# Moving the stage between attention and feed-forward into the attention loop

**Trace summary.** How to read it: one execution, slowest core, us unless ns; L and a number is a source line. 1 busy time by engine, 2 the same in 40 slices (tenths; PEclk the granted TensorE clock), 3 DMA queues, 4 the chain that set the end, 5 groups by cost and what they waited for, 6 DMA issues and landing times.

```text
span 717.1 us, 18514 instructions
## 1 busy us (share of the span) xinstructions
PE 632.2 (88%) x5110; PEld 452.2 (63%) x5111; DVE 397.9 (55%) x926; ACT 331.6 (46%) x556; POOL 293.3 (41%) x294
## 2 busy tenths in 40 slices
PE   0583799999992599989999999999999999999991
PEld 0573699999992475656666665565655656566551
DVE  5887478888774876986666443333333333333330
ACT  0464344444441796545555334444444444444440
POOL 9200024444446400077778713343434434334342
PEclk9987799999996558999999999999999999999997
DMA  7898233333330101367665338988888888888883
GB/s 227 255 327 230 78 92 91 91 91 91 91 105 1 61 1 54 134 209 243 235 239 210 138 101 130 143 135 135 133 140 137 132 140 140 137 135 137 134 121 43
DMA packets 205643, 98.02 MB, mean 137 GB/s; under 512 B 130496, under 2 KB 198336, under 8 KB 205616
## 3 DMA queue, kind: packets, MB, share of 16 engines
q1 hardware_dynamic: 163936, 68.07, 39.1%
q0 software_dynamic: 14064, 20.45, 15.5%
q10 hardware_dynamic: 27616, 9.17, 5.1%
HBM read 36.30 MB, written 33.42 MB: 97 GB/s over the span
## 4 chain that ended last, share of the span: by engine, by line
PE 73%; DMA 13%; DVE 6%; issue 3%; POOL 2%; ACT 1%; POOLq 0%; SPq 0%; DVEq 0%; ACTq 0%
PE ps L1303 30%; PE ps L1311 15%; PE ps L1222 11%; DMA out_dram<-y,slot_meta 9%; PE ps L1257 3%; DMA xs<-in_x_dram 3%; PE ps L1198 2%; PE ps L1193 2%; PE ps L1328 2%; PE ps L1159 2%; PE ps L1207 2%; DMA qk_split<-split 1%; PE ps L1195 1%; PE ps L1143 1%; PE ps L1208 1%
## 5 line engine op out<-in xcount | busy, mean ns | idle before, releaser
L1303 PE MATMUL ps<-w,slot_xt 128*128 x852 | 195.3, 379 | 0.1
L545 POOL DMA_INDIRECT out_dram<-y,slot_meta x71 | 110.9, 1562 | 184.9 <-DMA out_dram<-y,slot_meta 138.4
L1073 DVE TENSOR_TENSOR hid<-act_g,ps 128x512 f32<-128x512 f32 x103 | 70.7, 686 | 134.6 <-PE ps L1303 122.5
L1303 PEld LDWEIGHTS ps<-w,slot_xt 128*128 128x128 f16 x852 | 83.3, 98 | 86.0 <-issue 0.6
L1311 PE MATMUL ps<-w,stage 128*128 x852 | 104.7, 273 | 2.8 <-DMA stage<-stage 2.8
L523 POOL DMA_INDIRECT slots<-xr,slot_i x64 | 74.9, 1170 | 77.3 <-DVE slot_i L1031 58.1
L1311 PEld LDWEIGHTS ps<-w,stage 128*128 128x128 f16 x852 | 83.0, 98 | 28.1 <-issue 4.2
L1222 PE MATMUL ps<-v_ext,cmat 128*128 (+1 forms) x768 | 94.5, 275 | 0.5 <-DVE hbuf L877 0.5
L715 ACT ACTIVATE stage<-hid 128x512 f16<-128x512 f32 x71 | 44.7, 630 | 102.5 <-DVE hid L1073 102.5
L1222 PEld LDWEIGHTS ps<-v_ext,cmat 128*128 128x128 f32 x768 | 90.7, 192 | 0.6 <-issue 0.6
L1303 PE MATMUL ps<-w,xt 128*128 128x512 f16 x384 | 89.9, 385 | 0.7 <-ACT xt L662 0.7
(11 more groups left out here) (198 smaller groups left out, 854.8 us busy)
## 6 DMA issues: line engine op xcount, KB each, us to landing
stage<-in_L_ffn_ew_dram SPq DMA_DIRECT2D x24, 512.0 KB, 3.6
qk_split<-split ACTq DMA_DIRECT2D x16, 512.0 KB, 5.0
qs<-qk_split SPq DMA_DIRECT2D x48, 128.0 KB
ks<-qk_split SPq DMA_DIRECT2D x48, 128.0 KB
xs<-in_x_dram SPq DMA_DIRECT2D x16, 256.0 KB, 3.8
c_raw<-in_ctx_dram SPq DMA_DIRECT2D x16, 256.0 KB, 5.4
out_dram<-y SPq DMA_DIRECT2D x32, 128.0 KB, 2.6
stage<-in_L_ffn_sw_dram SPq DMA_DIRECT2D x3, 512.0 KB, 3.6
```

Of the source, the lines that this page charges most:

```text
L545: nc.gpsimd.indirect_dma_start(out=out, out_offset=bass.IndirectOffsetOnAxis(ap=slot_meta[:, u, E:E + 1], axis=0), in_=y[:, u % 2], in_off ...
L1073: nc.vector.tensor_tensor(hid[:], act_g[:], ps[:, 2 + p], ALU.mult).then_inc(hid_ready, 1)
L1303: last = nc.tensor.matmul(ps[:, 2 * m + p], x_t[:, D * a + P * c:D * a + P * (c + 1)], w, start=k == 0, stop=k == len(terms) - 1)
```

**Timings so far.**

- median of 3 runs: 720.1 us (720.07 to 722.51)
- the profiled execution: 719.19 us, span 717.1 us
- mean granted clock of TensorE: 0.939
- TensorE busy: 632.2 us (88%)
- VectorE, ScalarE, GpSimd busy: 397.9, 331.6, 293.3 us

**Task.**

```python
# attention, for each batch and head (q from layernorm(x), k = v = context)
cs = jnp.cumsum(log_sigmoid(fg), axis=1)
log_D = where(tril, cs[:, :, None] - cs[:, None, :], -inf) + ig[:, None, :]
D_mat = exp(log_D - max_log_D)
C = einsum('hsd,htd->hst', qh, kh) / sqrt(DH) * D_mat
normalizer = maximum(abs(C.sum(-1, keepdims=True)), exp(-max_log_D))
h = einsum('hst,htd->hsd', C / (normalizer + EPS), vh)      # then a layernorm over D, times ln_scale
x = x + tanh(g_xattn) * h
# feed-forward on xn = layernorm(x)
gate_out = xn @ gate_w
top_v, top_i = top_k(gate_out, 2)                            # softmax of the two gives w
swiglu = lambda x, w1, w2, w3: (silu(x @ w1) * (x @ w2)) @ w3
out = sum_e swiglu(xn, ew1[e], ew2[e], ew3[e]) * w[..., e] + swiglu(xn, sw1, sw2, sw3)
x = x + tanh(g_ffn) * out
```

**Patch.**

- Normalising, splitting and logits of a batch are done in the attention loop: statistics 3, rows 4, logits 6 batches behind (`LAG`). ScalarE normalises, GpSimd makes the low part, and DMA transposes turn the rows in place of TensorE. Logits of the last 6 batches stand between the first shared steps.
- A shared step takes half the hidden width of two tiles with the weights stationary, so the hidden part comes out turned already; its rows are turned by DMA. TensorE's turns are gone. The shared weights have a place of their own and are split in the attention loop.
- The two choices are made in two parts (24 and 8 tiles) between shared steps; routing is spread over steps 2 to 12.
- All slots are filled in advance with the empty row by plain DMA from ScalarE's queue: 24 tiles at the end of the preparation, 4 tiles in each of 12 batches of the loop. The 15 fills after the scatter are gone.
- The mixing products stream 46 columns of the values in place of 33.

The core of the diff:

```diff
-    HSIDE = TPB * (NH // 2) * (DH + 1)
+    CW = 46
+    HSIDE = TPB * (NH // 2) * CW
-    PADS = E + NT - TOP * TT
+    FILL = 4
+    FILL_FIRST = 24
+    LOGITS = 3 * P
+    LAG = 6
...
 # sync
+            def turn_rows(b, u):
+                sp.wait_ge(row_lo, b + 1)
+                if not isinstance(b, int) or b > 1:
+                    sp.wait_ge(logits_done, TPB * (b - 1))
+                sp.sem_inc(turn_order, 1)
+                for t in range(TPB):
+                    sp.dma_start_transpose(slot_xt[:, 2 * u + t], ...
+            def load_and_turn(b, u, i):
+                load_heads(b, u, i)
+                turn_rows(b - LAG, (u - LAG) % 2)
...
 # gpsimd
+            def row_low(b, slot):
+                pool.wait_ge(row_hi, b + 1)
+                rows = xr[:, at(TPB * b, TPB)]
+                nc.gpsimd.tensor_tensor(rows[:, :, D:2 * D], xn[:, slot], rows[:, :, 0:D], ALU.subtract).then_inc(row_lo, 1)
+            def finish(b, u, i):
+                if within(b, 2, B):
+                    scale(b - 2, u)
+                    residual(b - 2, u)
+                if within(b, 3, B):
+                    x1_factors(b - 3, 1 - u)
+                if within(b, 4, B):
+                    row_low(b - 4, u)
...
 # scalar
+            def fill_slots(first, count):
+                act.dma_start(slots_k[:, at(first, count)],
+                              pad_row[:].unsqueeze(1).broadcast_to([P, count, ROW // 2])).then_inc(slots_filled, 16)
+            for k in range(4):
+                fill_slots(FILL_FIRST // 4 * k, FILL_FIRST // 4)
...
             def decays_and_normal(b, u, i):
                 for pair in range(NH // 2):
                     decays(NH // 2 * b + pair, pair % 2)
+                    if pair == 1 and within(b, 4, B):
+                        normal_rows(b - 4, u)
                     if pair == 2 and within(b, 2, B):
                         normal_heads(b - 2, u)
+                if not isinstance(b, int) or 2 <= b < B - 2:
+                    fill_slots(FILL * b + (FILL_FIRST - 2 * FILL), FILL)
...
 # vector
+            mix_and_finish(B, 0, 0)
+            mix_and_finish(B + 1, 1, 0)
+            read_logits(EARLY_TILES)
+            shared_step(0, 0, 0)
+            shared_step(1, 1, 0)
+            mix_and_finish(B + 2, 0, 0)
+            dve.wait_ge(lg_read, 1)
+            first_choice(EARLY_TILES)
+            shared_step(2, 2, 0)
+            second_choice(EARLY_TILES)
+            shared_step(3, 3, 0)
+            shared_step(4, 0, 1)
+            shared_step(5, 1, 1, late_choices)
+            shared_step(6, 2, 1, routing_ranks)
+            shared_step(7, 3, 1, expert_starts)
+            shared_step(8, 0, 2, both_slots)
+            shared_step(9, 1, 2, softmax_weights)
+            shared_step(10, 2, 2, expert_weights)
+            shared_step(11, 3, 2, tile_experts)
+            shared_step(12, 0, 3, tile_borders)
...
 # tensor
-                                v_ext[:, at(TPB * b + kt), h, :].rearrange("p o e -> p (o e)"),
+                                v_flat[:, at(NH * VW * TPB * b + (NH * VW * kt + VW * h), CW)],
...
+            def late_logits(b):
+                if b == B - LAG:
+                    pe.wait_ge(h_read, 2 * B)
+                for t in range(TPB):
+                    logits(b, b % 2, b // 2, t)
+            def up_pair(n, p, q, w):
+                wait_from(pe, hid_ready, n - 1)
+                for m, done in ((0, up1), (1, up2)):
+                    for jj in range(2):
+                        j = 2 * p + jj
+                        terms = [(c, a, g) for c in range(C) for a, g in ((0, 0), (1, 0), (0, 1))]
+                        for k, (c, a, g) in enumerate(terms):
+                            last = nc.tensor.matmul(ps[:, 2 * m + p, S * jj:S * (jj + 1)],
+                                                    w[m][:, g, HID * c + P * j:HID * c + P * (j + 1)],
+                                                    xt[:, 2 * q:2 * q + 2, C * a + c],
+                                                    start=k == 0, stop=k == len(terms) - 1)
+                    last.then_inc(done, 1)
+            def shared_step(n, u, i):
+                m, p, q = 2 * i + u // 2, u % 2, u // 2
+                if not isinstance(n, int) or n > 1:
+                    if p == 0:
+                        wait_from(pe, y_ready, m - 2)
+                    down_pair(n - 2, p, 5 - q, sw)
+                if p == 0:
+                    for t in range(TPB):
+                        pe.wait_ge(xt_in[2 * q + t], 16 * i + 16)
+                up_pair(n, p, q, sw)
```

More of the change, by code:

```diff
@@ L16 @@
+import math
 from contextlib import ExitStack
@@ L211, in flamingo_block @@
         hid = sb("hid", [P, HID], F32)
-        hid_t = sb("hid_t", [P, 2, HID], F16)
+        hid_t = sb("hid_t", [P, 2, 2, HID], F16)
         y = sb("y", [P, 2, D], F32)
[L215 to L245, removed]
@@ L372, in shared_turn @@
[L372 to L383, removed]
@@ new lines, in turn_pair @@
+            def turn_pair(m, q, last_use=None):
+                if not isinstance(m, int) or m > 1:
+                    sp.wait_ge(up2, 2 * m - 2)
+                    sp.sem_inc(turn_order, 1)
+                for t in range(TPB):
+                    sp.dma_start_transpose(xt[:, 2 * q + t],
+                                           xr[:, at(TPB * m + t), 0:2 * D].rearrange("p o d -> p (o d)")
+                                           ).then_inc(xt_in[2 * q + t], 16)
+            for b in range(2, 6):
+                load_heads(b, b % 2, b // 2)
@@ new lines, in load_and_turn @@
+            def load_and_turn(b, u, i):
+                load_heads(b, u, i)
+                turn_rows(b - LAG, (u - LAG) % 2)
+            for b in range(6, 8):
+                load_and_turn(b, b % 2, b // 2)
+            looped(sp, 2, 8, B - 2, load_and_turn)
+            for b in range(B - 2, B):
+                load_and_turn(b, b % 2, b // 2)
+            for m in range(2):
+                turn_pair(m, m)
+            for b in range(B - 6, B - 2):
+                turn_rows(b, b % 2)
+            turn_pair(2, 0)
@@ new lines, in _, with store_shared, next_piece @@
+            turn_rows(B - 2, 0)
+            turn_pair(3, 1)
+            turn_rows(B - 1, 1)
+            def store_shared(m):
+                sp.wait_ge(y_ready, m + 1)
+                sp.dma_start(out_v[:, at(TPB * m, TPB)], y[:]).then_inc(y_out, 16)
+            def next_piece(k):
+                sp.wait_ge(piece_lo, k - 1)
+                load_piece(sp, expert_piece((k - 3) // 3, (k - 3) % 3), k % 2)
+            for n in range(4, TT):
+                if n % 2 == 0:
+                    store_shared(n // 2 - 2)
+                if n == 5:
+                    next_piece(5)
+                    next_piece(6)
+                if 10 <= n < PIECES + 3:
+                    next_piece(n - 3)
+                if n % 2 == 1 and 3 < n // 2 + 2 < B:
+                    turn_pair(n // 2 + 2, n // 2 % 2)
@@ L404, in _ @@
                 load_rows(k, k, 0)
-            for n in (TT - 2, TT - 1):
-                store_shared(n, n % 2)
+            store_shared(B - 2)
             def turn_and_load(k, u, i):
@@ L474, in scale, with residual @@
                 nc.gpsimd.tensor_tensor(h_shift[:, slot], h_shift[:, slot], h_scale[:, slot], ALU.mult).then_inc(h_rstd, 1)
-            def residual(b):
-                h_n, x_n = (a[:, at(TPB * b, TPB)] for a in (hbuf, xs))
+            def residual(b, slot):
+                h_n, x_n = hbuf[:, slot], xs[:, at(TPB * b, TPB)]
                 pool.wait_ge(h_normal, b + 1)
@@ L525, in _ @@
                         in_=xr_w[:, t, :], in_offset=None).then_inc(scattered, 16)
-            pool.wait_ge(routed, 4)
-            for c in range(PADS):
-                nc.gpsimd.indirect_dma_start(
-                    out=slots, out_offset=bass.IndirectOffsetOnAxis(ap=pad_slot[:, c:c + 1], axis=0),
-                    in_=pad_row[:], in_offset=None).then_inc(scattered, 16)
-            for p in range(2):
-                pool.wait_ge(y_out[p], 16 * TT // 2)
+            pool.wait_ge(routed, 3)
+            pool.wait_ge(y_out, 16 * B)
             def add_rows(k, u, i):
@@ new lines, in decays_and_normal @@
+                if isinstance(b, int):
+                    if b in (1, 2, 4):
+                        k = b // 2 if b > 1 else 0
+                        piece_high(k, k % 2, k // 2)
+                    if b in (3, 4, 6):
+                        k = b - 1 if b < 6 else 4
+                        act.wait_ge(piece_lo, k - 1)
+                        load_piece(act, sw_pieces[2] if k == 2 else expert_piece(0, k - 3), k % 2)
+            for b in range(8):
+                decays_and_normal(b, b % 2, 0)
@@ L889, in head_mean_var, with residual_stats, residual_mean_var, piece_low @@
                 last.then_inc(h_mv_ready, 1)
-            def residual_stats(b, t):
+            def residual_stats(b, slot, t):
                 if t == 0:
```

(110 more changed lines are left out.)

507 lines of the change are left out of this document (219 added, 288 removed).

**Forecast.** The prediction took TensorE to set the pace in the attention loop, then starve at the half clock, and VectorE to pace shared steps: 720 - 43 + 6 - 3 + 2 = 682, with overlap 678 us, range 658 to 702.

**Outcome.** Change in run time: -4.7%.

The kernel took 687.46 us (median of 4 runs, 686.25 to 688.79) beside 720.93 us for the kernel before (4 runs on the same chip): ratio 0.9534, 95% interval 0.9504 to 0.9564. The profiled execution of it took 688.5 us, span 686.8 us, where the one before had 717.1.

The account below looks back on a forecast made before the run.

Parts of the forecast that it names:

- The stage between loop and shared steps: Between attention loop and first shared product at 277.05 us: about 43 of 57 us go as row work moves into the loop.
- the 14 us: Last batches' residual, divisions and statistics, expected to remain between the loop and VectorE's first shared product.
- The loop: Attention loop: about 120 added small products cost 11 us at most; 6 us taken, as they stream 8 columns.
- The wider products: Mixing products in the attention loop: their added width was priced at nothing.
- The preparation: Before the loop: filling slots beside the loads of the gates, and more GpSimd work, cost about 2 us.
- The shared steps: Shared phase: VectorE takes about 4 us a step, about 5 in steps 2 to 12 with routing; 3 us saved.
- The overlap: Behind the loop: late residuals overlap with the first two up products, lowering the sum from 682 to 678 us.
- The expert steps: Expert phase after the shared steps: expected to stay as it was, with no term in the sum.
- the two main terms: The 43 us taken off between loop and shared product, and the 3 us saved in the shared steps.
- The other side: Attention loop: transposes and fills delay head loads, TensorE loses its clock, 0.9 us more per pair, 736 us; slower 0.05.

**Why the prediction came out as it did.**

The forecast was 678 us with a range of 658 to 702; 687.46 us was measured, so the direction and the range hold, and the gain is 33.5 us where 42 were forecast.

**The main cause of the gain** is that normalising, splitting, turning and the logits of 10 of 16 batches run beside the attention loop. With only that put back behind the loop, and the rest of the change kept, the kernel took 727.3 us (one execution) and not 687.5, so the move is worth about 40 us. In that kernel TensorE waited 42.3 us for turned rows at the half clock ahead of its first shared product; inside the loop the same work made the loop 3.7 us longer. The rest of the change gained nothing by itself: that kernel is 8.6 us slower than the kernel before.

Point by point, in differences of the profiled spans:

- **The stage between loop and shared steps.** The forecast took 57 us for it, up to 277.05 us, of which 14 would stay ahead of VectorE's first shared product, and took off 4 more for late residuals that overlap with the first two up products: 47 us less. By TensorE's starts, 51.1 us became 3.0: 48.1 less. That the two are near is in part luck, as they count between different marks: the first shared product of the kernel before starts at 270.9 us, and 277.05 is the second tile's; nor did TensorE starve up to it, being busy 18.8 us from 250 to 270 us at the half clock. By VectorE's first shared product, for which the 14 us were meant, 55.9 us (219.8 to 275.7) became 11.0 (233.7 to 244.7): 44.9 less, beside 43 forecast ahead of the 4. TensorE starts sooner, as it has four tiles of logits and the products of the first step to do meanwhile.
- **The loop, forecast +6 us, measured +9.0.** The logits cost less than forecast, 30 ns a product and 3.6 us in all: two pairs of heads take 4.60 us with six of them and 4.42 without. The Trainium skill (TensorE: Matmul & The Clock Gate, "Wait — 56ns, not 53.3ns?") gives about 25 ns as the least time from one small product to the next; the trace's 30 lie above it and agree. What was left out is 2.7 us of waiting between 100 and 160 us, for VectorE with the shared weight pieces and for the first transposes, and 1.3 us at the end, where the clock fell during the last 24 mixing products (4.14 us, not 2.84). The wider products cost 0.01 us per pair, 0.6 us; the remaining 0.8 us is not attributed.
- **The preparation, forecast +2 us, measured +4.9.** Filling the slots was rightly named as the cost, and the size was too small. The gate parts that the loop waits for were stored at 74.00 us in 5.09 us, before the change at 71.42 in 2.70; with no fill in the preparation it was 70.86 and 2.58, and the first mixing product came at 81.1 us in place of 86.7. As the kernel before has it at 81.8, nothing is left for the added work on GpSimd that the forecast also named.
- **The shared steps, forecast -3 us.** From VectorE's first shared product to the first expert product, 146.6 us became 143.2: 3.4 less, as forecast. From TensorE's first shared product it is 151.4 and 151.3. TensorE's work in a step went from 4.55 to 3.9 us, 21 us in 32 steps, and came back as waits: about 20 us of them between the first shared and the first expert product, by the windows, where there had been 3. The forecast had VectorE set the pace, and left out GpSimd's scatter, which starts behind VectorE's routing (at 295.7 us, 51.0 behind VectorE's first shared product; 27.2 before the change) and issues its last of 64 transfers at 382.3 us. It ends this phase in the profile of the kernel after, but only about 1.2 us behind the last weight piece on VectorE. With half of the transfers left out the first expert product came at 382.6 us and not at 388.0, then held by that piece, which was itself 4.1 us earlier. So two chains end this phase almost together. The 15 fills behind the scatter, which started from 397.2 to 414.9 us before the change, are gone; no run puts them back alone, and what they would cost here stays open.
- **The overlap, forecast -4 us.** From the last mixing product to the first expert product 202.5 us became 154.3, 48.2 less, where 43 + 4 + 3 = 50 were forecast. By VectorE's marks the first and the last of these terms measured 44.9 and 3.4, which is all of it. So nothing was left for the 4 us: the 14 us were already counted up to VectorE's first shared product, behind TensorE's first up products.
- **The expert steps, forecast unchanged, measured +4.0 us.** TensorE waited 5.4 us for the scattered rows, the granted clock fell to half, and the first 12 products took 4.63 us, not 2.75. From the first product to the fourth group it took 14.5 us (388.0 to 402.5), before the change 10.8 (422.3 to 433.1). About 1.9 us of the 3.7 more are the half clock, 1.3 a second group of 12 down products of the shared steps that now stands behind the first expert product, and the rest is waiting. With half of the scatter left out the clock fell all the same, behind 4.2 us of waiting for the weight piece, and the first 12 products took 4.46 us.

Direction and range held, and so did the two main terms, by VectorE's marks. What failed are four terms of the sum: the loop (+9.0 for +6), the preparation (+4.9 for +2), the overlap counted twice, and the expert steps put at nothing (+4.0). Against the forecast they make +3.0, +2.9, +1.8 (with the two main terms) and +4.0 us, together the 11.7 us between the forecast and measured differences of the spans.

**The other side.** The forecast's way to a slower kernel was that transposes and fills in the loop hold TensorE up until it loses its clock, at 736 us. This kernel does not do that, but it stands beside it. With all fills in the loop it took 752.7 us: in the profiled execution the clock fell at 143 us, right behind a wait of 1.3 us for a transpose, and stayed down to the loop's end. With mixing products of 33 columns six of eleven executions lost the clock (in the one that was profiled at 112 us, in the loop) and took 750.7 to 790.4 us, the others 685 to 690; with 46 columns all ten took 686 to 692. If the width made no difference, the losses would fall that way in 0.9% of the drawings, so that the width matters is likely and not proven, and by what path it would is open. The forecast priced the wider products at nothing, which was right for their cost (0.6 us), and very likely wrong for their worth. The thirteen added columns compute nothing that is used, and with them, and the fills placed as in this kernel, the clock held in every execution seen.

**What to carry to other kernels.**

Before moving a stage beside a loop that is bound by one engine, price it at what that engine gets to do and wait for, not at the moved work: here 42 us of waits became 3.7 us of a longer loop. When an engine is relieved, as TensorE by 21 us in the shared steps, ask which chain ends second, and which third; here VectorE's and the scatter behind its routing ended about 1 us apart, and of the 21 us only 3 came out. Count every term between the same two marks: a stage measured up to one engine and a remainder measured up to another invite counting an overlap twice. And run a kernel whose TensorE has short waits in a long dense stretch ten times, not three: one fallen clock cost 65 to 105 us here, and it showed in only some executions.

**What the runs showed of the hardware.**

- The granted clock fell from 1.00 to 0.50 (2.4 to 1.2 GHz) behind a wait of only 0.79 us in one execution with 33 columns and 1.3 us in one with all fills in the loop, and did not come back for 158 and over 220 us, with TensorE busy in every window of the loop in between. It came back in the shared steps. Waits of 0.6 to 0.8 us at other places of the same loops left it at 1.00. In the kernel before it also stayed at 0.50 from 250 to 270 us, with TensorE busy 18.8 of 20 us on turns of the rows and logits. That windows stand at 1.00 or 0.50, with values between only where it changes, agrees with the two states that the Trainium skill (TensorE: Matmul & The Clock Gate, "What's actually happening") names. It also says that activity releases the throttle; here a loop of fp32 mixing products and short bf16 and fp16 products, busy throughout by the records, did not release it.
- The fall is not determined by the program: with 33 columns the same kernel kept the clock in five executions and lost it in six, with means from 0.818 to 0.874, so at different times.
- fp32 products of 46 columns take the same time as those of 33: 1.33 and 1.31 us for 12.
- Beside four plain transfers of 816 KB to DRAM on ScalarE's queue a store of 384 KB on SyncE's queue took 5.09 us; with these transfers moved into the loop it took 2.58.
- Issuing a DMA transpose takes the queue about 1.2 us (1.19 to 1.83 for 32 of them).
